# Tied attention output: each position mixed by its own 64 rows in 64x32 array tiles, with values and gates projected side by side

**Profiler page.** How to read it: one execution, slowest core, us unless ns; L and a number is a source line. 1 busy time by engine, 2 the same in 40 slices (tenths; PEclk the granted TensorE clock), 3 DMA queues, 4 the chain that set the end, 5 groups by cost and what they waited for, 6 DMA issues and landing times. The chain is left out here.

```text
span 1420.1 us, 58410 instructions
## 1 busy us (share of the span) xinstructions
PE 1315.2 (93%) x22799; PEld 1150.4 (81%) x22799; DVE 1099.1 (77%) x2401; ACT 1028.9 (72%) x5728; POOL 806.0 (57%) x766
## 2 busy tenths in 40 slices
PE   3799999999999999999999888889899999969998
PEld 2699999999999999999999877889577878755565
DVE  2889899989999999989898867745468777764554
ACT  6799999989898989898988345554455555645554
POOL 3488888888888888888887725220820010122221
PEclk9999999999999999999999999999899999989999
DMA  8222222222222222222220050040200000013444
GB/s 262 99 87 92 88 91 91 92 92 91 91 92 91 92 92 91 92 92 92 90 100 3 1 120 3 3 180 4 61 32 4 33 33 33 33 41 72 96 90 89
DMA packets 84116, 107.48 MB, mean 76 GB/s; under 512 B 70738, under 2 KB 73682, under 8 KB 74706
## 3 DMA queue, kind: packets, MB, share of 16 engines
q1 hardware_dynamic: 81506, 99.76, 22.3%
q10 hardware_dynamic: 2352, 4.19, 1.0%
HBM read 87.17 MB, written 18.87 MB: 75 GB/s over the span
## 5 line engine op out<-in xcount | busy, mean ns | idle before, releaser
L515 ACT ACTIVATE x_bank<-x_bank 128x64 f32<-128x64 f32 x2016 | 414.1, 265 | 44.8 <-PE x_bank L649 44.7
L515 ACT ACTIVATION_READ_ACCUMULATOR x_bank<-x_bank 128x1 f32 x2016 | 392.6, 215 | 0.0
L442 POOL TENSOR_TENSOR wv<-wv 128x1024 f32<-128x1024 f32 x189 | 275.5, 1458 | 21.6 <-DVE wv L918 11.7
L699 PE MATMUL v_bank<-w_v,pixel 128*128 128x128 f32 x1496 | 214.8, 287 | 2.9
L686 PE MATMUL k_bank<-w_k,pixel 128*128 128x128 f32 x1536 | 210.3, 285 | 3.5 <-DVE kq L870 3.5
L686 PEld LDWEIGHTS k_bank<-w_k,pixel 128*128 128x128 f32 x1536 | 193.0, 197 | 7.3 <-DVE kq L870 4.1
L699 PEld LDWEIGHTS v_bank<-w_v,pixel 128*128 128x128 f32 x1496 | 191.6, 197 | 9.0 <-DVE wv L918 7.3
L918 DVE TENSOR_TENSOR wv<-v_bank,weight 128x512 f32<-128x512 f32 x251 | 170.0, 677 | 32.5 <-PE v_bank L699 26.8
L870 DVE TENSOR_TENSOR kq<-k_bank,q 128x512 f32<-128x512 f32 x256 | 174.4, 681 | 2.0 <-PE k_bank L686 1.8
L428 POOL TENSOR_TENSOR f<-pixel 128x1024 f32<-128x1024 f32 x48 | 113.5, 2364 | 80.4 <-ACT pixel L504 80.4
L878 DVE TENSOR_REDUCE l_bank<-kq 128x128 f32<-128x1024 f32 x128 | 155.9, 1218 | 0.0
(11 more groups left out here) (228 smaller groups left out, 2724.9 us busy)
## 6 DMA issues: line engine op xcount, KB each, us to landing
zT<-in_x SPq DMA_DIRECT2D x62, 1024.0 KB, 5.1
tokens_buffer<-h_scratch SPq DMA_DIRECT2D x1, 6144.0 KB, 18.4
h_scratch<-tokens_buffer SPq DMA_DIRECT2D x6, 1024.0 KB, 4.2
res<-h_scratch SPq DMA_DIRECT2D x32, 192.0 KB, 2.6
out<-final SPq DMA_DIRECT2D x32, 192.0 KB, 2.4
h_scratch<-tokens_buffer SPq DMA_DIRECT2D x2, 2048.0 KB, 15.9
zT<-in_x ACTq DMA_DIRECT2D x2, 1024.0 KB, 6.4
h_scratch<-in_txt SPq DMA_DIRECT2D x1, 2048.0 KB, 10.6
```

The costliest lines, as they stand in the source:

```text
L442: pool.tensor_tensor(s[:, 0:m], s[:, 0:m], s[:, m:2 * m], ALU.add).then_inc(agg_part, 1)
L515: last = act.activation(bank[:, n], bank[:, n], ACT.Square, accum_out=squares[slot % 2][:, group, img:img + 1])
L699: last = pe.matmul(bank[:, j, :], patches(slot, half, i, j), k.w_v[:], start=True, stop=True)
```

**Old kernel.**

| | us |
|---|---|
| median of 3 runs | 1422.02 (1420.6 to 1422.8) |
| the profiled execution's own time | 1421.81 |
| its span | 1420.1 |
| TensorE busy (matmul / weight load) | 1315.2 (93%) / 1150.4 (81%) |
| VectorE busy | 1099.1 (77%) |
| ScalarE busy | 1028.9 (72%) |
| GpSimd busy | 806.0 (57%) |

**Task.**

```python
def _L0_attn_ref(m, gamma, beta, Wq, Wk, Wv, Wg, bg, Wo, bo):
    N, L, D = m.shape                     # 64, 384, 64
    H, C = (N_HEAD, C_HEAD)               # 8, 32
    mn = ...                              # layer norm of m
    q = (mn @ Wq).reshape(N, L, H, C)
    k = (mn @ Wk).reshape(N, L, H, C)
    v = (mn @ Wv).reshape(N, L, H, C)
    g = jax.nn.sigmoid(mn @ Wg + bg).reshape(N, L, H, C)
    scale = 1.0 / math.sqrt(C) / math.sqrt(L)
    att = jnp.einsum('slhc,tlhc->sth', q, k) * scale
    att = jax.nn.softmax(att, axis=1)
    o = jnp.einsum('sth,tlhc->slhc', att, v) * g
    return o.reshape(N, L, H * C) @ Wo + bo
...
h = h + _L0_attn_ref(_layernorm(h, axis=-1), ...)
h = h + _L0_ffn_ref(_layernorm(h, axis=-1), ...)
```

**Change tried.** The two real positions of a tile position are now kept apart as two "sides". The values of side 0 go to partitions 0 to 63 and those of side 1 to partitions 64 to 127, so a value matmul of 128x128 becomes two of 128x64, with 256 moving columns each as before. The gates are projected in the same form from re-ordered columns, and ScalarE writes them position by position. The mixing uses a plain 64x64 matrix per head on both halves of the partitions (`att_rows`): each position has its own matmul of 64 rows x 32 columns with 64 moving columns, where before one matmul of 128 rows x 32 columns with 128 moving columns served two positions. There are twice as many mixing matmuls, and they are issued in two units of a chunk instead of four. VectorE's multiply reads gates in order and writes its result with a step of two elements. The `parity` tile, and the eight VectorE operations that spread the attention matrices, are replaced by one copy. The hunks that only take `parity` out of the set-up are left out below.

```diff
--- before.py
+++ after.py
...
@@ -172,7 +172,6 @@
 
         step(dve.tensor_scalar(self.k.mean_ident[:], self.k.ident[:], 1.0 / 16, None, ALU.mult))
 
-        step(dve.tensor_reduce(self.k.parity[:], self.k.ident[:].rearrange("p (t a) -> p a t", a=2), AX, ALU.add))
         dve.wait_ge(self.loaded, 16 * self.LOADS)
 
         step(dve.tensor_tensor(self.wkv[:], self.wkv[:], self.kvw_row[:], ALU.mult))
@@ -1066,11 +1065,11 @@
         split = [t.sb(f"attn_split{i}", [P, GROUPS, 2, 64], F16) for i in range(2)]
         qk = [t.sb(f"qk{i}", [P, 2, 32, 2, 64]) for i in range(2)]
         score, top, denom, inv = t.sb("score", [P, 4, 64]), t.sb("stop", [P, 4]), t.sb("sdenom", [P, 4]), t.sb("sinv", [P, 4])
-        att2 = t.sb("att2", [P, 4, 64, 2])
+        att2 = t.sb("att2", [P, 4, 2, 64])
         bank = [t.ps(f"qk_bank{i}", [P, 4, 2, 2, 32]) for i in range(4)]
         s_bank = t.ps("score_bank", [P, 4, 64])
         turn_bank = [t.ps(f"attn_turn{i}", [P, 8, P], F16) for i in range(2)]
-        t_bank = [b[:].rearrange("p s k h c -> p (s k h c)") for b in bank]
+        t_bank = bank[0][:].rearrange("p s k h c -> p s (k h c)")
         stored, rooting = t.sem("stored"), t.sem("rooting")
         centred, scaled, weighted, norm_ready = t.sem("centred"), t.sem("scaled"), t.sem("weighted"), t.sem("norm_ready")
         hi_ready, split_ready, turned, z_moved = t.sem("hi_ready"), t.sem("split_ready"), t.sem("turned"), t.sem("z_moved")
@@ -1171,7 +1170,8 @@
                 score_sums(len(UNITS) - 1, 0, 32)
                 pe.wait_ge(vec, 6)
                 for g in range(4):
-                    pe.transpose(t_bank[g][:, 0:P], att2[:, g].rearrange("p t a -> p (t a)"), k.ident[:]).then_inc(att_turned, 1)
+                    last = pe.transpose(t_bank[:, g], att2[:, g].rearrange("p a t -> p (a t)"), k.ident[:])
+                last.then_inc(att_turned, 1)
 
             @block.scalar
             def _(act):
@@ -1322,15 +1322,10 @@
                 dve.reciprocal(inv[:], denom[:]).then_inc(vec, 1)
                 dve.wait_ge(vec, 5)
                 for a in range(2):
-                    last = dve.tensor_tensor(att2[:, :, :, a], score[:], spread(inv[:], 2, 64), ALU.mult)
+                    last = dve.tensor_tensor(att2[:, :, a, :], score[:], spread(inv[:], 2, 64), ALU.mult)
                 last.then_inc(vec, 1)
-                for g in range(4):
-                    dve.wait_ge(att_turned, g + 1)
-                    for h in range(2):
-                        last = dve.tensor_tensor(k.att_blocks[:, 2 * g + h].rearrange("p (s a) -> p s a", a=2),
-                                                 spread(t_bank[g][:, 64 * h:64 * h + 64], 2, 2),
-                                                 spread(k.parity[:], 1, 64), ALU.mult)
-                    last.then_inc(att_used, 1)
+                dve.wait_ge(att_turned, 1)
+                dve.tensor_copy(k.att_rows[:].rearrange("p (g h) s -> p g (h s)", h=2), t_bank[:]).then_inc(att_used, 1)
 
 
 
@@ -1340,12 +1335,11 @@
 
 
 
-    CH, CHUNKS, LAG = 8, 24, 7
-    UNITS = 4
+    CH, CHUNKS, LAG, UNITS = 8, 24, 7, 4
     with ExitStack() as stack:
         t = Memory(nc, stack)
         v = [t.sb(f"v{i}", [P, CH, 256]) for i in range(2)]
-        gate = [t.sb(f"gate{i}", [P, 2, P, CH]) for i in range(2)]
+        gate = [t.sb(f"gate{i}", [P, UNITS, CH, 64]) for i in range(2)]
         gatedT = [t.sb(f"gatedT{i}", [P, 2, CH, P]) for i in range(2)]
         var, root, half_sq = (t.sb(n, [P, 2 * CH]) for n in ("ffn_var", "ffn_root", "ffn_half_sq"))
         rstd = [t.sb(f"ffn_rstd{i}", [P, 2 * CH]) for i in range(2)]
@@ -1353,7 +1347,7 @@
         split = [t.sb(f"ffn_split{i}", [P, CH, 2, 64], F16) for i in range(2)]
         v_bank = t.ps("value_bank", [P, 2, 256])
         g_bank = t.ps("gate_bank", [P, 64, CH])
-        o_bank = [t.ps(f"o_bank{i}", [P, CH // 2, P]) for i in range(UNITS)]
+        o_bank = [t.ps(f"o_bank{i}", [P, CH, 64]) for i in range(UNITS)]
         r_bank = t.ps("r_bank", [P, CH, 64])
         z_bank = t.ps("z_bank", [P, CH, P], F16)
         v_mm, g_mm, v_ready = t.sem("v_mm"), t.sem("g_mm"), t.sem("v_ready")
@@ -1374,8 +1368,7 @@
         def inside(n):
             return 0 <= n < CHUNKS
 
-        z_tokens = zT[:].rearrange("p b l -> p (b l)").rearrange("p (t l) -> p t l", l=192)
-        zcols = zT[:].rearrange("p b l -> p (b l)").rearrange("p (t l) -> p l t", l=192)
+        z_sides = zT[:].rearrange("p b l -> p (b l)").rearrange("p (s a l) -> p a s l", a=2, l=192)
         z_rows = zT[:].rearrange("p b l -> p (b l)").rearrange("p (t l) -> p t l", l=192)
         with nc.Block() as block:
             @block.sync
@@ -1416,8 +1409,9 @@
                     wait(pe, v_ready, 4 * n + a)
                     for i in range(2):
                         for part in range(2):
-                            last = pe.matmul(v_bank[:, i], zcols[:, n * CH + 2 * a + i, :], k.w_vg[:, part, 0:256],
-                                             start=(part == 0), stop=(part == 1))
+                            for side in range(2):
+                                last = pe.matmul(v_bank[64 * side:64 * side + 64, i], z_sides[:, side, :, n * CH + 2 * a + i],
+                                                 k.w_vg[:, part, 0:256], start=(part == 0), stop=(part == 1))
                     last.then_inc(v_mm, 1)
 
                 def project_gates(n, q):
@@ -1425,19 +1419,20 @@
                     wait(pe, gate_ready, 4 * n + q)
                     for part in range(2):
                         last = pe.matmul(g_bank[:], k.w_vg[:, part, 256 + P * half:256 + P * half + P],
-                                         z_tokens[:, 64 * side:64 * side + 64, n * CH:n * CH + CH],
+                                         z_sides[:, side, :, n * CH:n * CH + CH],
                                          start=(part == 0), stop=(part == 1))
                     last.then_inc(g_mm, 1)
 
-                def mix(n, par, unit):
-                    half, first = unit // 2, unit % 2 * (CH // 2)
+                def mix(n, par, half):
                     pe.wait_ge(v_ready, 4 * n + 4)
-                    wait(pe, gated_ready, UNITS * (n - 1) + unit + 1)
-                    for i in range(CH // 2):
+                    wait(pe, gated_ready, UNITS * (n - 1) + 2 * half + 2)
+                    for i in range(CH):
                         for h in range(4):
                             head = 4 * half + h
-                            last = pe.matmul(o_bank[unit][32 * h:32 * h + 32, i], v[par][:, first + i, 32 * head:32 * head + 32],
-                                             k.att_blocks[:, head], start=True, stop=True)
+                            for side in range(2):
+                                rows = slice(64 * side, 64 * side + 64)
+                                last = pe.matmul(o_bank[2 * half + side][32 * h:32 * h + 32, i], v[par][rows, i, 32 * head:32 * head + 32],
+                                                 k.att_rows[rows, head], start=True, stop=True)
                     last.then_inc(mixed, 1)
 
                 def output(n, par):
@@ -1474,8 +1469,7 @@
                             project_values(n, a)
                             project_gates(n, a)
                         if a < 2 and inside(n - 1):
-                            mix(n - 1, 1 - par, 2 * a)
-                            mix(n - 1, 1 - par, 2 * a + 1)
+                            mix(n - 1, 1 - par, a)
                         if a == 2 and inside(n - 2):
                             output(n - 2, par)
                         if a == 3 and inside(n - 6):
@@ -1488,14 +1482,14 @@
             def _(act):
                 def values(n, par, a):
                     act.wait_ge(v_mm, 4 * n + a + 1)
-                    wait(act, mixed, 4 * (n - 2) + 4)
+                    wait(act, mixed, 2 * (n - 2) + 2)
                     act.activation(v[par][:, 2 * a:2 * a + 2], v_bank[:], ACT.Copy, scale=1.0 / 64).then_inc(v_ready, 1)
 
                 def open_gates(n, par, q):
-                    half, side = q // 2, q % 2
+                    half = q // 2
                     act.wait_ge(g_mm, 4 * n + q + 1)
                     wait(act, gated_ready, UNITS * (n - 2) + UNITS)
-                    act.activation(gate[par][:, half, 64 * side:64 * side + 64], g_bank[:], ACT.Sigmoid, bias=k.bg_col[:, half:half + 1],
+                    act.activation(gate[par][:, q], g_bank[:].rearrange("p s i -> p i s"), ACT.Sigmoid, bias=k.bg_col[:, half:half + 1],
                                    scale=1.0 / 64).then_inc(gate_ready, 1)
 
                 def move_experts(a):
@@ -1534,12 +1528,12 @@
                     dve.wait_ge(rooting, count[0])
 
                 def multiply(n, par, unit):
-                    half, first = unit // 2, unit % 2 * (CH // 2)
-                    dve.wait_ge(gate_ready, 4 * n + 2 * half + 2)
+                    half, side = unit // 2, unit % 2
```

(15 more changed lines are left out.)

**Forecast.** The prediction took TensorE to bound the changed stage at 10.43 us a chunk and summed 1422 - 29 (mixing) + 11 (shape changes) - 1 (hand-over, tail) = 1403, leaning careful to 1406 us, range 1386 to 1448.

**Effect.** The edit cost 1.8% of the run time.

| | before | after |
|---|---|---|
| median | 1422.41 us (1420.6 to 1424.37, 4 runs) | 1447.60 us (1445.83 to 1449.4, 4 runs) |
| ratio | 1 | 1.0177, 95% interval 1.0158 to 1.0196 |
| span of the profiled execution | 1420.1 us | 1446.4 us |
| instructions | 58410 | 65267 |
| TensorE busy, matmuls | 1315.2 us (93%) | 1315.8 us (91%) |

The kernel became slower by 1.8%. The stage that was changed takes 29.9 us more in the profiled executions. It begins 3.4 us earlier, which says nothing of the change: over the traces of this case its start moves between 993.0 and 1000.1 us, with the same or nearly the same code ahead of it. So the slowdown lies inside the stage.

What follows compares the result with a forecast made beforehand.

Steps and rivals of the forecast that it cites:

- The small matmuls go at 8 to 9 ns each: Mixing: the new small matmuls take 8 to 9 ns each, against 26.4 ns before; 256 at 8.5 are 2.2 us.
- the 29 us forecast: Mixing: 2.6 us a chunk instead of 3.8 saves 1.2 us a chunk, 29 us over 24 chunks.
- 256 of them at that pace fill a chunk, since six loads start in the first 0.05 us of mixing: Mixing: issue can go at some 8 ns a pair; 256 take 2.2 us, plus 0.4 us for two shape changes.
- More changes of tile shape cost about 0.45 us a chunk, 11 us: Value and gate groups: four to five more shape changes at 0.1 us, some 0.45 us a chunk, 11 us in all.
- The shorter hand-over of the attention matrices and the faster tail give perhaps 1 us: Attention-matrix hand-over and tail multiply: both get shorter, perhaps 1 us saved.
- VectorE's multiply gets faster and gains nothing: VectorE's multiply, 1108 ns with strided gates, should fall, but it waits for TensorE, so the gain stays off the path.
- The strongest way to a slower end is that small tiles keep 16.4 ns, 1452 us: Mixing: small tiles keep the 64x64 form's 16.4 ns, 4.6 us a chunk, about 1452 us; slower overall had 0.30.

**Why the prediction was wrong.**

The main cause of the measured 25 us is that TensorE runs out of instructions. The change doubles the mixing instructions of a chunk from 128 to 256 of each kind (weight load and matmul) and lets them go at 10.3 ns instead of 26.4 ns a pair, in two bursts of 128 pairs, the mixing halves. Instruction packets of some 16 KB, 256 instructions each, don't arrive in time, and TensorE stands still, mostly in the middle of a mixing half: between 1012 and 1252 us the trace has 23 gaps of over 0.7 us between matmul starts, of 0.8 to 2.1 us each, where the kernel before has none. In mixing the breaks come to 0.61 us a half on average, 29 us over the 48 halves of the stage. Four measurements show it. With only the mixing matmuls of the kernel before cut in two, in unchanged tiles, the kernel took 1449.5 us, as much as the whole change. With the change and twice the streamed columns for each mixing matmul it took 1442.1 us, no more than the change itself at 1447.6. In every one of the 23 gaps TensorE went on 1.21 to 1.57 us after an instruction packet had ended. And every one begins at the same place in the count of TensorE's instructions by blocks of 256, as a gap must that waits for the next packet.

Point by point:

- *The small matmuls go at 8 to 9 ns each.* Nearly right: where mixing runs through, 128 instructions take 1.32 us, 10.3 ns each, and a half takes 1.41 us with the change of shape behind it where I had put 1.3. That is 0.96 us saved a chunk, 23 us, instead of the 29 us forecast.
- *256 of them at that pace fill a chunk, since six loads start in the first 0.05 us of mixing.* This step failed. A burst of six weight loads was read as a pace of pairs that issue can hold over hundreds of instructions; such a burst cannot show how fast the next instructions come. The forecast priced each instruction by the array and put its delivery at nothing. A half of 128 pairs took 1.41 us where it ran through and 2.02 us on average.
- *More changes of tile shape cost about 0.45 us a chunk, 11 us.* About right: the group of value matmuls, four times a chunk, went from 0.52 to 0.65 us, 0.13 x 4 = 0.52 us a chunk, 12 us. With the values alone in that shape the kernel took 1436.3 us, 15 us more than before, with 0.70 us a group, so this cost is shown by itself. The Trainium skill states in "TensorEngine Tiling (Array Packing)", section "Key Properties", that a change of tiling mode drains TensorE; the longer value groups between gates of another shape agree, though these runs don't separate a drain from the doubled number of weight loads.
- *The shorter hand-over of the attention matrices and the faster tail give perhaps 1 us.* Of the right size, as far as one execution of each kernel tells: from the end of VectorE's normalising of the matrices to the first value load 2.2 us instead of 2.4, and from the last mixing load to the first feed-forward load 21.0 instead of 22.3.
- *VectorE's multiply gets faster and gains nothing.* Right: 1108 to 691 ns, and its wait for TensorE grew by 51 us.
- *The strongest way to a slower end is that small tiles keep 16.4 ns, 1452 us.* The measured 1447.6 us lies near it by luck, as the mechanism was another: the tiles run at 10.3 ns. A right number for the wrong reason would have led to another tile shape as the remedy; the run with only the number of mixing instructions doubled shows that the old shape with that many instructions is as slow.

What the sum should have been: 1422 - 23 + 12 + 29, and 9 us for the rest (breaks in the other groups and slower turns: 0.08 + 0.2 + 0.09 us a chunk over 24 chunks), is 1449 us. The terms for the breaks are read from the trace after the change, so this sum explains the time and would not have forecast it.

Two things stay open. That packets and breaks go together is shown, and so is that the number of instructions makes them; whether a longer look ahead or a quicker landing would cure them is not shown by any run. And the blocks of 256 instructions don't end at the same places of each chunk, so neither do the breaks, and their length in one execution is only known from its trace.

**What to carry to other kernels.**

Count a change's instructions as well as its array work: dividing a matmul into smaller tiles saves streaming, but at some 10 ns a pair of weight load and matmul, two bursts of 128 pairs in a chunk outran the delivery, and the breaks cost 29 us where the small tiles had gained 23. A wait put down to "issue" in the middle of a group of independent instructions, some 1.2 to 1.6 us after the end of a packet of the instruction queue, is the sign; before a pace measured in a short burst is multiplied by hundreds, look for the longest stretch in the trace that holds it. Fewer instructions for the same tiles are the cure that was measured: with the operands of mixing in fp16, one pair of instructions a matmul instead of two, the changed kernel took 1373.0 us, at lower precision.

**What the runs showed of the hardware that I had not expected.**

- An instruction packet took 0.9 to 1.4 us, and TensorE went on 1.2 to 1.6 us after its end, so most of a break lies behind the end of the packet.
- Packets of 256 instructions never started less than 3.3 us apart between 1012 and 1252 us in any of the six traces (median 3.8 us with the change, 5.9 before), while one mixing half of 128 pairs, which is 256 instructions, ran through in 1.41 us.
- A store seems to delay the packets, as its timing suggests; no run tested it. In the kernel with only the number of mixing instructions doubled a store of 1 MB ran from about 1155 to 1158 us; packets came at 1150.58 and 1157.92 us, 7.3 us apart instead of about 3.8, and the break was 2.7 us long. The other four such stores between 1050 and 1260 us look the same: the next packet starts as the store ends, within 0.2 us, 6.5 to 7.8 us after the one before it, and two other long breaks (2.8 and 2.9 us) fall at the end of two of them. With the change itself, packets around its stores came 3.6 to 8.0 us apart. The windows around that first store, with the clock in the third column from the end:

```profile
1150.00:1157.60 7.60, 7.60 (x229) 6.24 (x220) 4.19 (x12) 4.70 (x8) 1.17 (x1) 1.00 0.35 140
1157.70:1160.30 2.60, 0.16 (x9) 0.03 (x1) 1.00 (x4) 0.05 (x1) 0.00 (x0) 1.00 0.02 6
1160.40:1161.90 1.50, 1.50 (x24) 0.97 (x27) 1.04 (x2) 0.52 (x2) 0.00 (x0) 1.00 0.04 11
1161.90:1165.30 3.40, 3.40 (x129) 3.23 (x121) 2.69 (x7) 0.65 (x2) 0.00 (x0) 0.50 0.02 5
```

- A long break costs twice: after these 2.6 us of standing still the granted clock fell to 0.50, the level of 1.2 GHz, for 3.4 us, and the next mixing half took 3.29 us of loads instead of 1.90. The same followed that kernel's two other long breaks. The change shows it too, after a break of 2.05 us at 1242.8 us (clock in the third column from the end):

```profile
1246.40:1249.90 3.50, 3.50 (x68) 3.50 (x68) 0.89 (x3) 0.63 (x2) 0.00 (x0) 0.52 0.01 2
```
